# Norm statistics in pieces, routing moved inside the attention steps, bias parts by way of DRAM

## The edit

- x is loaded in five pieces (tiles 0 to 1, 2 to 7, then three of eight) instead of four, and the first batch is normalised from its own piece. The shift and scale columns of wmod are loaded apart from the rest.
- The statistics of tiles 8 to 15 move into step 1, and those of tiles 16 to 31 are spread in twos and threes over steps 2 to 4 and 6 to 8, with their moments in steps 5 and 9 and their roots in steps 6 and 10.
- The biases are split on 16 partitions by VectorE before the first statistics, stored to DRAM, and read back onto three partitions; their loads are issued from ScalarE.
- The one-hot of a group's choices follows its top-two at once, the matmuls that count places come ahead of the next projections (and in another PSUM bank), and the places and row indices come right after the layer norm's shift in the next step instead of near its end. GpSimd takes a new group at the start of its step, and the root of the second norm moves one step later, behind that of the first.

```diff
 ZROWS = 8
+BROWS = 16
+STATS_AT = {2: (16, 17, 18), 3: (19, 20, 21), 4: (22, 23), 6: (24, 25, 26), 7: (27, 28, 29), 8: (30, 31)}
+MOMENTS_AT = {5: 3, 9: 4}
+SCALE_AT = {0: 1, 1: 2, 6: 3, 10: 4}
+SHIFT_AT = {6: 3, 10: 4}
 NSUP = BATCH // 2
...
     mod_d = nc.dram_tensor("mod_rows", [BATCH, 6 * C], F32).ap()
+    bias3_d = nc.dram_tensor("bias_rows", [3, B_ALL], BF16).ap()
     slot_d = nc.dram_tensor("slots", [SLOTS, PAY], F32).ap()
...
+        def pos_bank(g):
+            return 6 if route_bank(g) == 7 else route_bank(g)
         def logit_ps(g):
...
             n = TPB * GROUPS[g][1] + 1
-            return ps[:, route_bank(g), 288:288 + EXPERTS * n].rearrange("p (t e) -> p t e", e=EXPERTS)
+            return ps[:, pos_bank(g), 288:288 + EXPERTS * n].rearrange("p (t e) -> p t e", e=EXPERTS)
...
             load_x(0)
-            sp.dma_start(wmod[:, :], wmod_d).then_inc(ld_wmod, 16)
-            sp.dma_start(konst[0:3, K_SEL:K_ALL], const_d[0:3, K_SEL:K_ALL]).then_inc(ld_sel, 16)
-            sp.dma_start(bias[:, :], bias_d[0:1, :].to_broadcast([3, B_ALL])).then_inc(ld_bias, 16)
-            sp.dma_start(vec[:, :], vec_d).then_inc(ld_vec, 16)
-            sp.dma_start(konst[:, K_TRI:K_SEL], const_d[:, K_TRI:K_SEL]).then_inc(ld_const, 16)
+            sp.dma_start(wmod[:, 0:2 * C], wmod_d[:, 0:2 * C]).then_inc(ld_cols, 16)
+            load_x(1)
             sp.dma_start(wkvg[:, :], wkvg_d).then_inc(ld_kvg, 16)
+            sp.dma_start(wmod[:, 2 * C:6 * C], wmod_d[:, 2 * C:6 * C]).then_inc(ld_wmod, 16)
             sp.dma_start(wq[:, :], wq_d).then_inc(ld_q, 16)
-            load_x(1)
+            sp.dma_start(konst[:, K_TRI:K_ALL], const_d[:, K_TRI:K_ALL]).then_inc(ld_const, 16)
+            load_x(2)
             sp.dma_start(wo[:, :], wo_d).then_inc(ld_o, 16)
             sp.dma_start(wr[:, :], wr_d).then_inc(ld_r, 16)
-            load_x(2)
             load_x(3)
+            load_x(4)
             sp.dma_start(empty[:, :, :], empty_d).then_inc(ld_empty, 16)
...
             def step(s, half, j, key):
-                scatter_next(1)
-                if live(key, 0):
-                    pool.wait_ge(ms1_ok, s + 1)
-                    pool.tensor_tensor(r1[:, j % 2, :], ms1[:, j % 2, :], power[:, 0:TPB], ALU.pow).then_inc(r1_ok, 1)
-                scatter_next(2)
                 if key == 5:
...
                 scatter_next(1)
-                if s - 2 in ENDS:
-                    tiles = tiles_of(ENDS[s - 2])
-                    pool.wait_ge(ms2_ok, s - 1)
+                if live(key, 0):
+                    pool.wait_ge(ms1_ok, s + 1)
+                    pool.tensor_tensor(r1[:, j % 2, :], ms1[:, j % 2, :], power[:, 0:TPB], ALU.pow).then_inc(r1_ok, 1)
+                if key in SCALE_AT:
+                    norm_scale(SCALE_AT[key])
+                if s - 3 in ENDS:
+                    tiles = tiles_of(ENDS[s - 3])
+                    pool.wait_ge(ms2_ok, s - 2)
                     pool.tensor_tensor(xa[:, tiles, R2], ms2[:, tiles], power[:, tiles], ALU.pow).then_inc(r2_ok, 1)
-                if key in (1, 2, 3):
-                    norm_scale(key)
+                scatter_next(2)
+                scatter_next(1)
...
         def _(act):
+            act.dma_start(bias[:, 0, :], bias_d).then_inc(ld_bias, 16)
+            act.dma_start(vec[:, :], vec_d).then_inc(ld_vec, 16)
             act.wait_ge(ld_c, 16)
...
-            act.wait_ge(ld_bias, 16)
-            act.wait_ge(ld_sel, 16)
-            act.activation(bpart[:, 0, :], bias[:, :], ACT.Copy).then_inc(bias_first, 1)
-            act.wait_ge(bias_first, 1)
-            act.activation(bsum[:, :], bpart[:, 0, :], ACT.Copy, scale=konst[0:3, K_SEL:K_SEL + 1]).then_inc(bias_first, 1)
+            act.wait_ge(bias_ok, 1)
+            act.dma_start(bias3_d.rearrange("j (p i) -> p j i", p=BROWS), bpart[:, :, :]).then_inc(st_bias, 16)
             act.wait_ge(nmr_ok, 1)
...
                 q = j % 2
-                if key in (4, 8, 12):
-                    act.wait_ge(nmr_ok, key // 4 + 1)
+                if key in (1, 4, 8, 12):
+                    act.wait_ge(nmr_ok, key // 4 + 2)
                 if live(key, 0):
...
                     ins.then_inc(xhat_ok, 1)
+                if key == 0:
+                    act.wait_ge(st_bias, 16)
+                    act.dma_start(bias3[:, :], bias3_d).then_inc(ld_bias, 16)
                 if live(key, 1):
...
         def _(dve):
-            def norm_stats(i):
-                tiles = QUARTER[i]
-                dve.wait_ge(ld_x[i], 16)
-                for t in range(tiles.start, tiles.stop):
+            def norm_stats(tiles):
+                for t in tiles:
                     dve.bn_stats(stat[:, t, :], x[:, t, :]).then_inc(stat_n, 1)
+            def norm_moments(i):
+                tiles = PIECES[i]
                 dve.wait_ge(stat_n, tiles.stop)
...
             dve.tensor_copy(siluT[:, :], ps[:, 7, 0:BATCH]).then_inc(siluT_ok, 1)
-            norm_stats(0)
+            dve.wait_ge(ld_bias, 16)
+            for i in range(2):
+                dve.tensor_copy(bpart[:, i, :], bias[:, i, :]).then_inc(bias_step, 1)
+                dve.wait_ge(bias_step, 2 * i + 1)
+                dve.tensor_tensor(bias[:, i + 1, :], bias[:, i, :], bpart[:, i, :], ALU.subtract).then_inc(bias_step, 1)
+                dve.wait_ge(bias_step, 2 * i + 2)
+            dve.tensor_copy(bpart[:, 2, :], bias[:, 2, :]).then_inc(bias_ok, 1)
+            dve.wait_ge(ld_x[0], 16)
+            norm_stats((0, 1))
+            norm_moments(0)
+            dve.wait_ge(ld_x[1], 16)
+            norm_stats(range(2, 8))
+            norm_bias(0)
...
             dve.tensor_scalar(rows[:, :, C:2 * C], spread[:, :, C:2 * C], 1.0, None, ALU.add).then_inc(rows_ok, 1)
-            sel = konst[0:3, K_SEL:K_SEL + 3]
-            dve.wait_ge(bias_first, 2)
-            dve.wait_ge(ld_sel, 16)
-            dve.tensor_tensor(bias[:, :], bias[:, :], bpart[:, 0, :], ALU.subtract).then_inc(bias_step, 1)
-            dve.wait_ge(bias_step, 1)
-            dve.tensor_copy(bpart[:, 1, :], bias[:, :]).then_inc(bias_step, 1)
-            norm_bias(0)
-            dve.wait_ge(bias_step, 2)
-            dve.scalar_tensor_tensor(out=bsum[:, :], in0=bpart[:, 1, :], scalar=sel[:, 1:2], in1=bsum[:, :],
-                                     op0=ALU.mult, op1=ALU.add).then_inc(bias_step, 1)
-            dve.tensor_tensor(bias[:, :], bias[:, :], bpart[:, 1, :], ALU.subtract).then_inc(bias_step, 1)
-            def last_bias_part():
-                dve.wait_ge(bias_step, 4)
-                dve.scalar_tensor_tensor(out=bias3[:, :], in0=bias[:, :], scalar=sel[:, 2:3], in1=bsum[:, :],
-                                         op0=ALU.mult, op1=ALU.add).then_inc(bias_ok, 1)
...
                 dve.wait_ge(logit_ok, g + 1)
-                wait(dve, tanh_ok, g)
                 for t in range(n):
...
                 dve.wait_ge(top_ok, tiles_of(g).stop)
+                wait(dve, tanh_ok, g)
                 dve.tensor_tensor(ldiff[:, 0:n], top[:, 0:n, 1], top[:, 0:n, 0], ALU.subtract).then_inc(ldiff_ok, 1)
...
                                       ALU.add).then_inc(h_ok, 1)
-                if key in (2, 3, 4):
-                    norm_bias(key - 1)
+                if s - 4 in ENDS:
+                    route_place(ENDS[s - 4])
+                    route_slots(ENDS[s - 4])
                 if key == 0:
-                    last_bias_part()
+                    norm_moments(1)
                     modulation()
+                    norm_bias(1)
                     dve.wait_ge(ld_const, 16)
                     dve.wait_ge(ld_vec, 16)
+                if key == 1:
+                    dve.wait_ge(ld_x[2], 16)
+                    norm_stats(range(8, 16))
+                    norm_moments(2)
+                if key == 3:
+                    norm_bias(2)
                 if live(key, 2):
...
                                       by_halves(kab[:, 1, :, :])[:, :, ::-1, :], ALU.add).then_inc(ka_ok, 1)
-                if s - 4 in ENDS:
-                    route_hot(ENDS[s - 4])
                 if live(key, 2):
...
                     dve.reciprocal(rden[:, :, :], den[:, :, :]).then_inc(rden_ok, 1)
-                if s - 4 in ENDS:
-                    route_place(ENDS[s - 4])
                 if live(key, 2):
...
                     dve.tensor_tensor(qa[:, :], qab[:, 0:SEQ], qab[:, SEQ:2 * SEQ], ALU.add).then_inc(qa_ok, 1)
-                if s - 4 in ENDS:
-                    route_slots(ENDS[s - 4])
                 if s - 3 in ENDS and live(key, 1):
                     route_top(ENDS[s - 3])
+                    route_hot(ENDS[s - 3])
                 if live(key, 1):
...
                     route_top(ENDS[s - 3])
-                if key in (0, 1, 2):
-                    norm_stats(key + 1)
+                    route_hot(ENDS[s - 3])
+                if key in STATS_AT:
+                    if key == 2:
```

(66 more changed lines are left out.)

## What the kernel has to compute

```python
h = _layernorm(x) * (1 + ca) + sa
# inside _L0_attn_ref: x is h here
q = phi(apply_rope(heads(x @ Wq + bq)))
k = phi(apply_rope(heads(x @ Wk + bk)))
v = heads(x @ Wv + bv)
g = heads(jax.nn.sigmoid(x @ Wg + bg))
# scan over chunks of 64: S += k^T v, Z += sum k, out = g * (q S) / (q Z)
x = x + attention(rmsnorm(x, norm1_scale), ...)
# moe: router, top 2 of 8, each expert takes its first CAPACITY tokens
probs = softmax(xf @ router_W + router_b); topk_probs, topk_idx = top_k(probs, 2)
out[tok] += gate * (gelu(xf[tok] @ W1[e] + b1[e]) @ W2[e] + b2[e])
# outside
x = x + ga * (x + moe_out)
x = x + gb * (gelu((_layernorm(x) * (1 + cb) + sb) @ w1 + b1) @ w2 + b2)
```

## Baseline

| | |
|---|---|
| time, median of 3 runs | 335.73 us (335.14 to 336.31) |
| the profiled execution's own time | 336.0 us |
| its span | 334.1 us |
| PE busy | 278.0 us (83%) |
| DVE busy | 229.2 us (69%) |
| ACT busy | 175.7 us (53%) |
| POOL busy | 154.9 us (46%) |
| mean granted clock of PE | 0.932 of full speed |
| chain that ended last, by engine | PE 63%, DVE 13%, issue 8%, POOL 6%, DMA 4%, ACT 3% |

### Profiler output for the unedited kernel

The page is one execution under the profiler, slowest core; times in us unless marked ns, Lnnn a source line. Parts: engine busy times, 40 slices in busy tenths (PEclk is TensorE's granted clock), DMA queues, the critical chain, the costliest instruction groups (busy, mean ns, idle before and its releaser), DMA issues.

```text
span 334.1 us, 5970 instructions
## 1 busy us (share of the span) xinstructions
PE 278.0 (83%) x1705; PEld 206.5 (62%) x1705; DVE 229.2 (69%) x831; ACT 175.7 (53%) x523; POOL 154.9 (46%) x165
## 2 busy tenths in 40 slices
PE   2497879999999999952009999999999898999994
PEld 1064556676666666641006878888879686667774
DVE  3989959898998989873006455566576889854543
ACT  3456647877878787533004434433430468766551
POOL 2222030668686767667730056645575635332000
PEclk9969979999999999985557999999999899999999
DMA  7879952433333321011133144433313442420011
GB/s 237 244 166 222 247 154 100 155 120 115 111 123 118 126 100 43 32 41 50 49 105 96 32 144 143 136 106 99 110 42 102 127 147 79 126 66 31 31 34 63
DMA packets 41564, 36.52 MB, mean 109 GB/s; under 512 B 3576, under 2 KB 37129, under 8 KB 41532
## 3 DMA queue, kind: packets, MB, share of 16 engines
q1 hardware_dynamic: 33932, 27.50, 28.8%
q0 software_dynamic: 3328, 6.54, 5.8%
q10 hardware_dynamic: 4272, 2.10, 2.0%
HBM read 20.55 MB, written 15.99 MB: 109 GB/s over the span
## 4 chain that ended last, share of the span: by engine, by line
PE 63%; DVE 13%; issue 8%; POOL 6%; DMA 4%; ACT 3%; SPq 0%; POOLq 0%; DVEq 0%; ACTq 0%
PE ps L1311 10%; PE ps L1323 9%; PE ps L1382 9%; PE ps L1374 8%; PE ps L1156 5%; POOL slots L469 4%; PE ps L1206 3%; PE ps L1289 3%; PE ps L1150 3%; DMA xs<-slots 2%; PE ps L1239 2%; DVE qab L923 2%; PE ps L1165 2%; PE ps L1166 2%; PE ps L1299 1%
## 5 line engine op out<-in xcount | busy, mean ns | idle before, releaser
L469 POOL DMA_INDIRECT slots<-xa,row_u x64 | 64.5, 1008 | 28.4 <-issue 15.1
L533 POOL DMA_INDIRECT pairs<-ys,slot_tok x40 | 41.9, 1048 | 48.6 <-issue 29.6
L650 ACT ACTIVATE hid<-ps,bcol 128x384 f32<-128x384 f32 x64 | 30.4, 524 | 63.9 <-PE ps L1311 63.5
L1323 PEld LDWEIGHTS ps<-w,hid 128*128 128x128 f32 x320 | 39.7, 192 | 2.3 <-issue 1.0
L1323 PE MATMUL ps<-w,hid 128*128 128x128 f32 x320 | 40.0, 275 | 0.7 <-issue 0.7
L1311 PE MATMUL ps<-xeT,w 128*128 128x256 f32 (+1 forms) x128 | 40.0, 442 | 0.4 <-DVE xeT L970 0.4
L1374 PE MATMUL ps<-hT,f 128*128 128x256 f32 (+1 forms) x88 | 35.7, 504 | 2.7 <-ACT hT L669 2.5
L1382 PEld LDWEIGHTS ps<-f,hid 128*128 128x128 f32 x256 | 31.9, 192 | 8.5 <-ACT hid L683 5.3
L683 ACT ACTIVATE hid<-ps,vec 128x256 f32<-128x256 f32 (+1 forms) x44 | 24.9, 569 | 22.1 <-PE ps L1374 21.5
L1382 PE MATMUL ps<-f,hid 128*128 128x128 f32 x256 | 33.5, 277 | 1.0 <-ACT hid L683 0.9
L956 DVE TENSOR_SCALAR xs<-xs 128x128 f32<-128x128 f32 x40 | 8.6, 292 | 32.1 <-DMA xs<-slots 32.1
(11 more groups left out here) (166 smaller groups left out, 612.9 us busy)
## 6 DMA issues: line engine op xcount, KB each, us to landing
w<-in_w SPq DMA_DIRECT2D x16, 256.0 KB, 4.1
pairs<-res SPq DMA_DIRECT2D x8, 512.0 KB, 4.1
slots<-empty SPq DMA_DIRECT2D x8, 330.0 KB, 7.8
xs<-slots SPq DMA_DIRECT2D x8, 330.0 KB, 3.8
ac<-pairs SPq DMA_DIRECT2D x5, 512.0 KB, 3.9
x<-in_x SPq DMA_DIRECT2D x4, 512.0 KB, 7.3
rows<-mod_rows SPq DMA_DIRECT2D x14, 128.0 KB, 3.3
ac<-pairs SPq DMA_DIRECT2D x6, 256.0 KB, 3.0
```

The source lines that it names most:

```text
L469: pool.indirect_dma_start(slot_d[:, :], bass.IndirectOffsetOnAxis(row_u[:, t, k:k + 1], 0), xa[:, t, :], None, bounds_check=SLOTS - 1, oob ...
L533: pool.indirect_dma_start(pair_d[:, :], bass.IndirectOffsetOnAxis(slot_tok[q][:, t:t + 1], 0), ys[q][:, t, :], None, bounds_check=TOPK * T ...
L650: act.activation(hid[:, q, k, a:b], ps[:, 2 + 2 * (k % 2) + i, 0:b - a], ACT.Gelu, bias=bcol[:, q, k:k + 1]).then_inc(gelu_ok, 1)
L1323: ins = pe.matmul(ps[:, 6 + i, at:at + P], hid[:, q, k, P * t:P * t + P], w2[:, q, k, :], start=(k == 0), stop=(k == HB - 1))
```

## Forecast, written ahead of the run

Bounds: VectorE in the first five steps, TensorE nearly full between, GpSimd's scatters at attention's end. Terms 2.5 + 2.5 + 1 + 2.5 - 0.7 = 7.8 us gave 328.0 us, range 323.5 to 332.5 us.

## Measured

The kernel now needs 0.9% less time.

| | before | after |
|---|---|---|
| time, median of ten runs each | 335.44 us | 332.39 us |
| ratio of after to before | | 0.991, 95% interval 0.9887 to 0.9932 |
| the profiled execution's own time | 336.0 us | 332.04 us |
| its span | 334.1 us | 330.0 us |

The change makes the kernel 3.0 us faster, 0.9%. The forecast was 7.8 us, to 328.0 us.

The account below looks back on a forecast made before the run.

Parts of the forecast that it names:

- this term: Step 4: the 2.62 us wait for a quarter's reciprocal root goes, because that root now comes in step 1; 2.5 us gained.
- the first batch's earlier norm: Start: first batch no longer waits for eight tiles or bias arithmetic; about 1 us, as second batch's scaling awaits the modulation.
- taking two blocks of statistics off the chain: Two of three 2.48 us VectorE blocks spread over steps 2 to 9, half of them charged; about 2.5 us gained.
- The routing's price in the steps: Placing ahead of the query's feature map delays following matmuls in seven routing steps by about 0.1 us each; 0.7 us lost.
- The tail: End of attention: row indices 2 to 4 us earlier, GpSimd drops waits until dry before batches 12 and 13; 2.5 us gained.
- The forecast's strongest way to a slower kernel: Early placing and spread statistics stall TensorE 0.9 us per routing step, start gives only 3 us; about 339 us; slower: 0.06.

## Afterwards

### Why the forecast had the direction and not the size

**The main cause of the gain is one instruction in GpSimd's queue.** In the kernel before, the reciprocal root for the last quarter of the layer norm stood behind the root of the second norm, which waited for square sums that ScalarE takes in the next step. VectorE reads that root in step 4, long before its tiles come in batch 12, so it stopped for 2.62 us and TensorE after it for 2.08 us. Behind that stop TensorE also ran slower: its granted clock was 0.50, the lower of its two levels (1.2 of 2.4 GHz), from 47 to 49 us. Two groups of matmuls behind the wait, in the kernel before and then with only this instruction moved:

```profile
46.11 1.23 PE L1206 MATMUL ps<-state,qphi 128*64 128x144 f32 x8 [2.08 <-DVE qphi L879]
47.75 1.91 PE L1239 MATMUL ps<-hnT,wq 128*128 128x256 f32 x4
```

```profile
44.45 0.71 PE L1206 MATMUL ps<-state,qphi 128*64 128x144 f32 x8
45.37 1.03 PE L1239 MATMUL ps<-hnT,wq 128*128 128x256 f32 x4
```

Moving nothing but this instruction ahead, in the kernel before, brought 335.71 us to 333.45 us, ratio 0.9932 (0.9907 to 0.9956): about three quarters of the 3.0 us of the full change. The forecast had this term as 2.5 us, the wait alone. From the layer-norm product of batch 0 to that of batch 5 the kernel before takes 41.25 us, with only that instruction moved 37.77 us, and with only the routing part of the change (the order of routing on GpSimd, VectorE and TensorE, all else as before) 38.07 us, so the wait with what followed it cost 3.2 to 3.5 us. The forecast also credited it to the earlier statistics, with the root in step 1. After the change that quarter's root comes in step 10 (90.67 us), and the new order in GpSimd's queue, in the routing part, removes the wait without any other statistics; with the spread statistics and the old order, roots were waited for again, 1.18 us in step 6 and 1.77 us in step 10.

**The step that failed: an earlier start and spread statistics as a gain of their own.** The forecast gave 1 us to the first batch's earlier norm and 2.5 us to taking two blocks of statistics off the chain, on top of the root. Measured, both together show no gain beside the routing: the routing part alone took 332.35 us (ratio 0.989, 0.9847 to 0.9933), the full change 332.39 us (ratio 0.991, 0.9887 to 0.9932), with room in the intervals for some 1.6 us either way; in the traces it is 0.3 us at the last scatter. The start and the statistics without the routing, with the roots first in GpSimd's queue, took 333.32 us (0.9926, 0.9903 to 0.9948), as long as the moved root by itself, and with the roots behind the scatters 337.57 us (1.0036, 1.0002 to 1.007). Three things in the traces took it; only the third was tested by a run.

First, the earlier first norm did not reach TensorE. Batch 0's layer norm starts 2.7 us sooner (9.14 instead of 11.88 us), yet its projections start at 17.16 us, before at 16.97 us. ScalarE in the changed kernel, its waits in the first 20 us (us in total, times, longest), and then its timeline, with TensorE's first weight load for these projections (PEld) as the last line:

```profile
ACT xhat L575 <- DVE nmr L733: 5.7, 2, 4.9
ACT junk L611 <- DMA bias_rows<-bpart: 3.0, 1, 3.0
```

```profile
13.57 0.69 ACT L643 ACTIVATE hn<-h,r 128x128 f32<-128x128 f32 x2 [0.90 <-POOL r L502]
...
15.06 0.88 ACT L575 ACTIVATE xhat<-x,nmr,rstd 128x128 f32<-128x128 f32 x2 [0.80 <-DVE nmr L733]
15.85 0.45 ACT L584 ACTIVATE hnT<-ps,vec 128x256 f32<-128x256 f32 x1
...
16.41 0.13 PEld L1165 LDWEIGHTS ps<-bias,ones 3*128 3x128 bf16 x2 [1.81 <-DMA bias<-bias_rows]
```

ScalarE stands 3.0 us at the bias store's completion before it takes batch 0's square sums, and batch 0's transposed copy (hnT) then queues behind the scaling of batch 1, which waits for statistics that come behind the modulation. The forecast had seen the second of these and not the first. Nor would a quicker copy have been enough: the bias parts, read back from DRAM by a load issued at 11.44 us, released TensorE's first weight load only at 16.41 us.

Second, batch 2 waits for a DMA. Its shift and scale, issued at 18.98 us, land 6.07 us later, and the lead shrinks from 2.55 us at batch 1 to 1.22 us at batch 2.

Third, the spread pieces are not hidden. At batch 5 the full change is 2.27 us ahead of the routing part alone (47.47 and 49.74 us), at batch 10 it is 0.23 us behind (88.03 and 87.80 us) and at batch 15 0.51 us ahead (127.02 and 127.53 us). Leaving out the sixteen statistics instructions of steps 2 to 8, 3.2 us of VectorE's time, brought the changed kernel 1.2 us, to 331.22 us (2.5 us by the ratios to the kernel before), and 0.8 us at the last scatter in the trace; between batches 5 and 10 it took back 1.0 of the 2.5 us lost there. The moments in steps 5 and 9 go with most of the rest: with those instructions left out, the steps from batch 5 to 6 and from 9 to 10 still take 7.85 and 7.87 us, with the routing part alone 6.95 and 6.94 us. Some of it comes back in the steps behind. The forecast charged half of the statistics against a saving of 5 us and added 1 us for the first batch; at batch 5 the lead over the routing part alone was 2.27 us, and the pieces behind it took most of that back.

**The routing's price in the steps was set too low.** Two steps without statistics take 15.57 us instead of 15.12 us. Over the ten steps from batch 5 to batch 15 the kernel with only the routing part needs 77.79 us and the kernel before 75.67 us: 2.1 us lost where the forecast had 0.7 us. The timeline of TensorE after the change, counting ahead of the projections, and then its wait for the attention output:

```profile
126.84 0.18 PE L1206 MATMUL ps<-hot,tri 128*128 128x40 bf16 x1
126.87 0.18 PE L1207 MATMUL ps<-hot,tri 128*128 128x32 bf16 x1
126.89 0.34 PE L1210 MATMUL ps<-hot,ones 128*128 128x32 bf16 x8
127.17 0.49 PE L1165 MATMUL ps<-bias,ones 3*128 3x256 bf16 x2
127.59 1.58 PE L1171 MATMUL ps<-wkvg,hnT 128*128 128x128 f32 x8
...
131.35 0.33 PE L1264 MATMUL ps<-konst,o 128*128 128x128 f32 x1 [0.27 <-DVE o L915]
```

The counting takes 0.33 us (126.84 to 127.17 us) where TensorE had no wait. Behind the numerator's matmuls, where it lay before, TensorE now waits 0.27 us for VectorE's output product; in the kernel before the counting filled that place, and the same matmuls at 132.91 us had no wait. With counting and placing put back there, two steps took 15.30 us, so this explains about 0.27 of the 0.44 us. The rest is not settled; the early one-hot of the choices in VectorE's queue, which that kernel kept, was not tried apart.

**The tail was right in kind and a little low.** Early row indices shorten the way from batch 15's layer norm to the last scatter from 40.97 to 38.08 us, 2.9 us, where the forecast had 2.5 us. GpSimd runs dry ahead of batches 12 and 13, as forecast, for 3.14 us. The shorter tail pays for the routing's steps and a little more: the routing part alone, 0.989, against the moved root alone, 0.9932, is about 1.4 us, with intervals that overlap.

In sum at the last scatter, by the traces of before, the routing part alone and after: root 3.4 (0.2 of it because batch 0 came that much sooner in that trace), routing in the steps -2.1, tail 3.1, start and spread statistics 0.3, together 4.7 us. The span is shorter by 4.1 us, as 0.6 us is lost behind the scatters, and the medians differ by 3.0 us. The profiled executions (336.0 and 332.04 us) lie on either side of their medians (335.44 and 332.39 us), and that makes up 0.9 us.

The forecast's strongest way to a slower kernel, a stall of 0.9 us in each routing step, was of the right kind and twice too large: every second step routes, and two steps took 0.44 us more.

### What to carry to other kernels

Before spreading or shrinking the work in front of a wait, look at what stands ahead of the releaser in its own queue: here an idle GpSimd held a root behind an instruction that waited for another engine's next step, and turning two instructions round gave about three quarters of what a rewrite of the start and the routing gave. Count what follows a stop too: the 2.62 us of waiting cost 3.2 to 3.5 us. When two parts of a change remove the same wait, their gains don't add up; count the wait once and then ask what each part is worth without it. Small work spread over steps that another engine already fills is not free, and a transfer that is issued just in time becomes the wait as soon as the work ahead of it gets faster.

### What was not expected of the hardware

The bias parts' store to DRAM is 3 KB and took 6.0 us from issue to landing (issued at 5.38 us on ScalarE's queue), while loads of x and of the constants from SyncE's queue were on their way; the 24 KB load of vec that ScalarE had issued at 1.20 us took 2.1 us. The Trainium skill, in the section Key Constraints of Trainium Kernel Development and Optimization, says that DMAs from the queues of SyncE, ScalarE and GpSimd run on the same 16 engines and interleave, so that issuing from several engines only saves issue time; the trace agrees with that so far as the other queue did not make the store quick. How much of the 6.0 us is the company it had and how much its small pieces, no run here shows.

A short stop of TensorE cost more than its own length. In the kernel before it stood for 2.08 us, and its granted clock was then 0.50 from 47 to 49 us, so that four matmuls of the query projection took 1.91 us instead of 1.03 us. With the start and the statistics changed but the routing of before, it stood for 1.36 us in step 10, and the granted clock was 0.50 from 101 to 107 us, where the two steps from batch 11 to batch 13 took 18.25 us instead of 15.10 us. With the roots first in GpSimd's queue neither stop was there, and the granted clock was 1.00 in the same steps.
